# Six stage buffers and three places for split slabs, with the slab's split one slab ahead and VectorE's sums of slabs behind the operands' split

**Profiler page.** How to read it: one execution, slowest core, us unless ns; L and a number is a source line. 1 busy time by engine, 2 the same in 40 slices (tenths; PEclk the granted TensorE clock), 3 DMA queues, 4 the chain that set the end, 5 groups by cost and what they waited for, 6 DMA issues and landing times.

```text
span 2468.3 us, 27142 instructions
## 1 busy us (share of the span) xinstructions
PE 2349.8 (95%) x10208; PEld 1930.5 (78%) x10208; DVE 1632.2 (66%) x2120; ACT 1032.0 (42%) x1433; POOL 80.5 (3%) x35
## 2 busy tenths in 40 slices
PE   5996987799899999999999999999999999999999
PEld 4785775577688888888888888888888888888887
DVE  6944655578969446566977645656896935556685
ACT  3432322244355433235455442335446433324444
POOL 2200000022300000000000000000000000000000
PEclk9998998899999999999999999999999999999999
DMA  5556556666632322333232322233232322323221
GB/s 188 193 161 192 178 179 190 194 231 203 229 105 94 102 94 97 100 120 103 94 103 87 105 100 94 93 131 102 90 100 96 100 99 93 100 94 102 94 94 35
DMA packets 82660, 305.90 MB, mean 124 GB/s; under 512 B 9306, under 2 KB 9306, under 8 KB 81506
## 3 DMA queue, kind: packets, MB, share of 16 engines
q1 hardware_dynamic: 82530, 304.17, 37.8%
HBM read 267.42 MB, written 36.72 MB: 123 GB/s over the span
## 4 chain that ended last, share of the span: by engine, by line
PE 75%; DMA 11%; DVE 9%; issue 2%; POOL 1%; SPq 1%; ACT 0%; DVEq 0%; POOLq 0%; ACTq 0%
PE bank L715 25%; PE bank L716 25%; PE bank L717 25%; DMA stage<-w_slabs 10%; DVE w L427 3%; DVE t_lo L449 1%; DVE stage L254 1%; DMA kept<-stage 1%; DVE joined L438 1%; POOL stage L254 1%; SPq L282 1%; ACT w L331 0%; DVE odd L465 0%; DVE odd L497 0%; DMA odd<-x 0%
## 5 line engine op out<-in xcount | busy, mean ns | idle before, releaser
L715 PE MATMUL bank<-t_hi,w 128*128 128x512 f32 x3392 | 1333.7, 393 | 100.6 <-DVE t_lo L449 49.0
L716 PE MATMUL bank<-t_lo,w 128*128 128x512 f32 x3392 | 1329.0, 392 | 0.0
L717 PE MATMUL bank<-t_hi,w 128*128 128x512 f32 x3392 | 1328.2, 392 | 0.0
L715 PEld LDWEIGHTS bank<-t_hi,w 128*128 128x128 f32 x3392 | 642.4, 189 | 249.3 <-issue 66.5
L427 DVE TENSOR_TENSOR w<-stage,w 128x1024 fp32r<-128x1024 f32 x424 | 524.4, 1237 | 442.9 <-ACT w L331 442.8
L717 PEld LDWEIGHTS bank<-t_hi,w 128*128 128x128 f32 x3392 | 642.4, 189 | 134.9
L716 PEld LDWEIGHTS bank<-t_lo,w 128*128 128x128 f32 x3392 | 643.0, 190 | 133.1
L331 ACT ACTIVATE w<-stage 128x1024 fp32r<-128x1024 f32 x424 | 444.0, 1048 | 280.8 <-DVE stage L254 167.1
L345 ACT ACTIVATE t_hi<-joined 128x512 fp32r<-128x512 f32 x360 | 227.0, 632 | 794.7 <-PE bank L717 520.6
L449 DVE TENSOR_TENSOR t_lo<-joined,t_hi 128x512 fp32r<-128x512 f32 x360 | 263.7, 733 | 14.9 <-ACT t_hi L345 14.9
L345 ACT ACTIVATE t_hi<-odd 128x512 fp32r<-128x512 f32 x128 | 80.6, 630 | 241.1 <-PE bank L717 241.1
(11 more groups left out here) (43 smaller groups left out, 667.4 us busy)
## 6 DMA issues: line engine op xcount, KB each, us to landing
stage<-w_slabs SPq DMA_DIRECT2D x284, 512.0 KB, 3.7
stage<-kept SPq DMA_DIRECT2D x210, 512.0 KB, 3.2
kept<-stage SPq DMA_DIRECT2D x70, 512.0 KB, 6.1
odd<-x SPq DMA_DIRECT2D x8, 1024.0 KB, 7.8
out<-odd SPq DMA_DIRECT2D x8, 2.0 KB
cols<-columns SPq DMA_DIRECT2D x1, 28.0 KB, 1.7
bias_out<-out_bias SPq DMA_DIRECT2D x1, 0.0 KB
```

The costliest lines, as they stand in the source:

```text
L715: nc.tensor.matmul(to, wh, hi, start=k == 0 and not on, stop=False, skip_group_check=on)
L716: nc.tensor.matmul(to, wh, lo, start=False, stop=False, skip_group_check=on)
L717: done = nc.tensor.matmul(to, wl, hi, start=False, stop=end, skip_group_check=on)
```

**Old kernel.**

| what | us |
|---|---|
| median of three runs | 2470.88 |
| profiled execution | 2470.12 |
| its span | 2468.3 |
| TensorE busy | 2349.8 (95%) |
| VectorE busy | 1632.2 (66%) |
| ScalarE busy | 1032.0 (42%) |
| GpSimd busy | 80.5 (3%) |

**Computes.**

```python
IN, H1, H2, H3, H4, OUT = (512, 2048, 2048, 1024, 512, 1)
xw = x @ cross_w
h = x * xw[:, None] + cross_b + x
h = relu(h @ W1.T + b1)
h = relu(h @ W2.T + b2)
h = relu(h @ W3.T + b3)
h = relu(h @ W4.T + b4)
return h @ Wo.T + bo
```

**Patch.** Six stage buffers instead of four; three places for split slabs instead of four. ScalarE takes a slab's high part two slabs ahead of the step instead of three, VectorE its remainder one ahead instead of two. On VectorE the operand's split now stands behind the slab's remainder and ahead of the sum of a later slab (two ahead instead of three), and the first splits of the launch stand in another order. The store of a sum is issued one load later.

```diff
-RAWS = 4
-SLABS = 4
+RAWS = 6
+SLABS = 3
-AHEAD = 3
+AHEAD = 2
...
-                if g >= 1 and g - 1 in save_no:
-                    save(g - 1)
+                if g >= 2 and g - 2 in save_no:
+                    save(g - 2)
...
             split_tile(1)
-            split_slab(2)
             split_tile(2)
...
-            split_slab(0)
             multiply_feature(0, 0, 0)
             multiply_feature(0, 0, 1)
             add_feature(0, 0, 0)
             add_feature(0, 0, 1)
             join_tile(0)
+            split_slab(0)
+            split_tile(0)
             multiply_feature(0, 0, 2)
             multiply_feature(0, 0, 3)
-            split_tile(0)
             add_feature(0, 0, 2)
             add_feature(0, 0, 3)
             join_tile(1)
-            split_slab(1)
             split_tile(1)
...
-                if k % la.steps == 0:
-                    g = slab_of(n) + AHEAD
-                    if g in join_no and join_no[g][0] == "dve":
-                        join_slab(dve, nc.vector, g)
-                    if g - 1 in split_no:
-                        split_slab(g - 1)
+                g = slab_of(n) + AHEAD
+                if k % la.steps == 0 and g - 1 in split_no:
+                    split_slab(g - 1)
                 if n + 2 < len(order_of_tiles):
                     split_tile(n + 2)
+                if k % la.steps == 0 and g in join_no and join_no[g][0] == "dve":
+                    join_slab(dve, nc.vector, g)
                 beside(b, la, m, k)
```

**After the run.** The edit saved 2.9% of the run time.

| | before | after |
|---|---|---|
| median, us | 2471.26 (2468.71 to 2473.59, 4 runs) | 2400.35 (2399.39 to 2402.2, 4 runs) |
| ratio | | 0.9714 (95% interval 0.9697 to 0.9731) |
| profiled span, us | 2468.3 | 2398.5 |
| TensorE busy, us | 2349.8 (95%) | 2335.3 (97%) |
| VectorE busy, us | 1632.2 (66%) | 1639.3 (68%) |

A forecast was written before the change was run, and what follows sets the result against it. TensorE sets the time, except in the first block's layer 2, bound by the four-buffer ring of load, sum and remainder, not the DMA's rate. 2470.9 - 61 - 10 + 5 gave about 2405 us, range 2375 to 2435.

The forecast's parts named there:

- the ring: Layer 2, first block: load pair 5.58 us, sum 1.23, split remainder 1.15 freeing the next load's place; 8.44 us a slab.
- a late load would stop TensorE later: On VectorE, the sum no longer stands in front of the operands' splits; no separate size given.
- the ring with the store in it: Layer 2, first block: about 14 us with the store, spread over three slabs by six buffers, under 5 us each.
- the prediction's picture: Layer 2, first block: six buffers bring the ring under 5 us a slab, below TensorE's 5.47 us.
- 15 of 76 us of loss: Layer 2, first block: three stretches lose 76 us; 15 stay, as two loads and a store need an estimated 4.9 us.
- The start and layer 3: The launch's start and the first block's third layer should gain about 10 us more.
- The cost of splitting only one slab ahead: First two layers: late VectorE delays TensorE some 2 us a few times a block, 5 us in all.
- at worst 134: Delay of 2.4 us at each of 14 products of the first two layers in four blocks: 134 us, about 2535.
- 61 + 10 - 5: Forecast gain: 61 us in layer 2, first block, 10 in its layer 3 and the start, less 5 for late splits.

**Why the prediction was right, and which of its steps were not.**

The forecast was 2405 us; 2400.35 were measured, against 2471.26 before, ratio 0.9714. The gain came where it was looked for. Layer 2 of the first block fell from 389.00 to 332.75 us, the start with layer 1 from 117.75 to 106.00, layer 3 from 175.50 to 172.25, and the last three blocks stayed (1741.8 and 1743.0 us).

**The main cause.** Before the change a summed slab of layer 2 cost 8.44 us, while TensorE needs 5.47 us for its products. VectorE takes its list in order. There the sum of a later slab, which waited for its loads (162.5 us in 35 waits, 63.1 in 23 after), stood ahead of the remainder that frees a buffer and of the operand remainder that TensorE wanted next (27.2 us of TensorE's waits, 0.8 after). With only four buffers the next loads could not start until that remainder was done. The change broke this ring in two ways at once. VectorE's new order alone, with four buffers, took layer 2 from 389.00 to 346.00 us and the time by the ratio 0.9806. All of the change but that order, six buffers included, took layer 2 to 348.25 and the time by 0.974. So the two are largely substitutes: 43.0 and 40.75 us of layer 2 apart, 56.25 together. Each time layer 2 then runs against the same next limit, a store every 7.1 to 7.2 us, which stood close behind before: between 142 and 267 us the queue waited 86.6 us for stores and 22.8 for the remainder.

**First step that failed: that the buffers alone held the ring.** The prediction read the 8.44 us from the chain rightly, and put them down to the four buffers: the load waits for a place, two slabs back. Of the new order it said only that a late load would stop TensorE later. The chain shows which work follows which, not whether a semaphore or mere position in the list made it wait. The remainder (1.15 us, right behind the sum in the chain) did not need that sum. The reordering alone, with four buffers, removed 43 us of layer 2.

**Second step that failed: that the ring with the store in it, spread over three slabs, would be under 5 us a slab.** With six buffers a load waits for a place three slabs back instead of two. But the change also issues a sum's store one load later. So each store again stands directly ahead of the loads that wait for it, as it did with four buffers, in one list that goes in order. In the chain after, a store begins every 7.1 us: two loads and a store issued, 6.2 us until the store has landed, the next two loads. The prediction spoke of the store, but not of where it stands in the queue. With the store one load earlier and nothing else altered, the kernel took 2368.08 us (ratio 0.9563 to the kernel before, which took 2476.51 beside it), and layer 2 took 304.75 us with TensorE busy all of it. There the prediction's picture holds. The same kernel with four buffers took 2431.63 us, with layer 2 at 351.75: what the buffers bring is 47 us of layer 2, and the later store gave 28 of them back.

The Trainium skill, "DMA: Bandwidth & Descriptors", section "Anatomy of one DMA — SWDGE (gpsimd) path", says that DMA engines do not wait on semaphores: a wait is held by the sequencer that issues, before dispatch. The trace agrees: the 64.5 us of waits for stores between 295 and 381 us are the issuing queue's. The second load of each pair, whose buffer by the program waits only for a sum, is issued behind the first (295.13 behind 294.76 us).

**The size of what stays.** The estimate was that 15 of 76 us of loss in layer 2 would stay, since the DMA would need 4.9 us a slab and TensorE 5.47. Against the 304.75 us of the undisturbed layer, the kernel before lost 84 us and the kernel after loses 28. The DMA was not the reason: with the store earlier it moved 241 GB/s instead of 208, and TensorE never waited there.

**Terms that made up for it.** The start and layer 3 were put at 10 us and gave 15. The cost of splitting only one slab ahead was put at 5 us, at worst 134. It shows as 11.1 us of short waits (nine, at most 1.5 us) for the slab's remainder in layer 2 of the first block, where loads came late anyway; with the store issued earlier these waits are gone although the split is still one slab ahead. The last three blocks show 1.2 us. So the sum 56 + 15 - 1 = 70 us stands where 61 + 10 - 5 = 66 had been forecast: a good total, in part by luck, from a gain in layer 2 put 5 us too high, a gain elsewhere put 5 us too low and a cost put 4 us too high.

What is open: layer 3 of the first block took 175.50 us before, 172.25 after and 163.75 with the store earlier, where its 673 products at 0.228 us would need about 153. No run isolated what holds it. The start ended at 111.5 us with four buffers and the earlier store, at 110.0 with six and the earlier store, and at 106.0 with six and the later store; the buffers alone gave little there. Before it was 117.75, and 117.25 with the new order alone. Whether the rest comes from the new order of the first splits, the split being nearer or the three places was not separated. These are figures of one trace each.

**What to carry to other kernels.**

When a chain shows load, sum, split, load, ask of each step whether a semaphore or only its place in an engine's list made it wait. Moving work that is ready ahead of work that waits for a transfer can do as much as more buffers: here 43 us of layer 2 against 40.75 for the rest of the change with its six buffers. Where one queue issues loads and stores in one order, look at what stands between a store and the loads that wait for it. Here, with the store directly ahead of them, each slab paid the store's whole 6.2 us; with one more slab's loads between, TensorE never waited in that layer. More buffers make room for that, so the number of buffers and the place of the store are set together. When one ring is broken, look for the next shortest one, including the one the change itself makes.

**What was not expected of the hardware.**

A store of 512 KB took longer to land behind a pair of loads than ahead of one. In layer 2 after, where each store was issued 0.05 us behind a pair of loads, the median was 6.2 us; with the store one load earlier, most were issued about 0.4 us ahead of a pair, and the median of the same 40 stores was 3.5. Two issues with the store one load earlier (start us, us to issue):

```profile
288.33 0.33 SPq L289 DMA_DIRECT2D kept<-stage  x1
288.76 1.21 SPq L282 DMA_DIRECT2D stage<-w_slabs  x2
```

The least, the median and the most of the 40 times to landing, after the change:

```profile
DMA to landing us min/median/max: 3.1/6.2/7.6
```

With the store one load earlier:

```profile
DMA to landing us min/median/max: 2.9/3.5/6.3
```

So the 7.1 us ring seems partly its own making: it started three transfers together and then waited for the one issued last. What in the order makes the store slow, no run shows.

Idle time also went with a lower clock. Before, in the stretch of 45 us with the most waits in layer 2 the granted clock was 0.81 and in all of layer 2 0.93; after it was 0.98, and with the store issued earlier and no waits 1.00. The sum of the idle time does not tell it: with the new order alone layer 2 was idle for 33.2 us, in three waits of 9.9 to 11.8 us for the most part, at a clock of 0.95; with the old order and six buffers it was idle for 32.4 us, mostly in waits of at most 1.7 us, at 0.99. TensorE's two levels are 1.2 and 2.4 GHz: behind the wait at 42 us of the kernel before, matmuls stand 0.43 us apart in the chain, against 0.23 at the full clock.
